# Message products with dense sums, and attention product and scan in ten pieces from PSUM

### What does this kernel compute?

```python
# layer 0: for each edge e, u and w run over MUL = 8, i over 3
x = silu(edge_radial @ W1 + b1); x = silu(x @ W2 + b2); tpw = x @ W3 + b3    # 256 weights
W00, W110, W01, W10 = four 8x8 blocks of tpw
m0 = ALPHA * (einsum('eu,euw->ew', hs_e * sh0, W00)
              + INV_SQRT3 * einsum('eui,ei,euw->ew', hv_e, sh1, W110))
m1 = ALPHA * (einsum('eu,ei,euw->ewi', hs_e, sh1, W01) + einsum('eui,euw->ewi', hv_e * sh0, W10))
agg = segment_sum(concat(m0, m1), dst) / sqrt(16)
x = layernorm(x + h_self + agg)
# layer 1
e = leaky_relu(s_src[src] + s_dst[dst], 0.01)
ex = exp(e - segment_max(e, dst)[dst])
out = segment_sum(x[src] * (ex / segment_sum(ex, dst)[dst]), dst)
x = layernorm(x + out)
```

### Which lines change?

In the message stage the columns of the weights are put in another order, so that both products are written with u innermost and `reduce` reads eight neighbours for each sum; it becomes two instructions. The sums, the edge factors and the messages are held feature by feature, with the edge innermost. ScalarE copies the 24 vector features of the gathered rows of two groups to a dense tile `hv`, which the second product and `bsum` read. In the attention stage the exponent and the product are held in PSUM, the scan reads them there and writes `got` in SBUF, the product is made in four pieces and the scan in six.

```diff
         big = sb("big", [P, TPAD * 4])
-        sh_v = big[:, :].rearrange("p (t k) -> p t k", k=4)
+        sh_v = big[:, :].rearrange("p (c k t) -> p c k t", k=4, t=CT)
...
         rows = sb("rows", [P, SLOTS, GT, XW])
         hid1 = sb("hid1", [P, HC])
         hid2 = sb("hid2", [P, 2, GC])
+        hv = sb("hv", [P, 2, HALF * GT, 3 * MUL])
         bprod = sb("bprod", [P, HALF * GT, 3, MUL])
-        prod_f = sb("prod", [P, 2 * GT * NC * MUL * MUL])
-        prod = prod_f[:, :].rearrange("p (b t j u w) -> p b t j u w", b=2, j=NC, u=MUL, w=MUL)
-        red = sb("red", [P, CT, NC, MUL])
-        tmp = sb("tmp", [P, CT, 3, MUL])
+        PA = GT * MUL * 3 * MUL
+        prod_f = sb("prod", [P, 2 * 2 * PA])
+        prod_a = [prod_f[:, 2 * i * PA:(2 * i + 1) * PA] for i in range(2)]
+        prod_b = [prod_f[:, (2 * i + 1) * PA:(2 * i + 2) * PA] for i in range(2)]
+        red = sb("red", [P, NC, MUL, CT])
+        tmp = sb("tmp", [P, 3, MUL, CT])
...
         ring = prod_f[:, 0:2 * BT * TW].rearrange("p (k t w) -> p k t w", k=2, w=TW)
         score = sb("score", [P, 2, BT])
         diff = sb("diff", [P, 2, BT])
-        acc = [msgs_f[:, i * TW * BT:(i + 1) * TW * BT].rearrange("p (f t) -> p f t", t=BT) for i in range(2)]
-        acc_f = [msgs_f[:, i * TW * BT:(i + 1) * TW * BT] for i in range(2)]
+        got_f = [msgs_f[:, i * TW * BT:(i + 1) * TW * BT] for i in range(2)]
+        got = [a.rearrange("p (f t) -> p f t", t=BT) for a in got_f]
         decay_f = msgs_f[:, 2 * TW * BT:3 * TW * BT]
         decay = decay_f.rearrange("p (f t) -> p f t", t=BT)
         enter1 = sb("enter1", [P, 1])
-        run = sb("run", [P, 2, BT + 1, SW])
+        run_at, run_size = 2 * BT * TW, 2 * (BT + 1) * SW
+        run = prod_f[:, run_at:run_at + run_size].rearrange("p (k t w) -> p k t w", k=2, w=SW)
 
         hid = pb("hid", [P, 2, 512])
         tpw = [pb(f"tpw{i}", [P, 3 * 512]) for i in range(2)]
 
         def tpw_v(b):
             return tpw[b][:, 0:GT * NTP].rearrange("p (t c) -> p t c", t=GT)
+
+        acc_f = [tpw[i][:, 0:TW * BT] for i in range(2)]
+        acc = [a.rearrange("p (f t) -> p f t", t=BT) for a in acc_f]
...
+            def spread_hv(n, it, h, count=HALF):
+                slots, tiles = slice(h * HALF, h * HALF + count), count * GT
+                act.wait_ge(rows_in[h], it * (16 * GT * HALF) + 16 * tiles)
+                act.activation(hv[:, h, 0:tiles, :], rows[:, slots, :, 3 * MUL:].rearrange("p k t c -> p (k t) c"),
+                               ACT.Copy).then_inc(hv_ready, 1)
...
-            def iteration(it, m, before, searching):
+            def iteration(it, m, before, searching, ahead=HALF):
 
                 for k in range(SLOTS):
                     g = it * SLOTS + k
                     hidden(g + 2, k % 2)
+                    if k % HALF == HALF - 1:
+                        h = k // HALF
+                        spread_hv(it * 2 + h + 1, it + 1 if h else it, 1 - h, ahead if h else HALF)
                     if k == 1:
...
             def rows_out(b, k):
                 act.wait_ge(scanned1, b + 1)
-                act.activation(run[:, k, 1:, 0:TW], acc[k].rearrange("p f t -> p t f"), ACT.Copy)\
+                act.activation(run[:, k, 1:, 0:TW], got[k].rearrange("p f t -> p t f"), ACT.Copy)\
                    .then_inc(run_ready, 1)
...
             dve.wait_ge(w3_in, 32)
-            w110 = w3s[:, 0:MUL * MUL]
+            w110 = w3s[:, 0:3 * MUL * MUL].rearrange("p (w u) -> p w u", w=MUL)[:, :, 0:MUL]
             dve.tensor_scalar(w110, w110, 1.0 / 3.0 ** 0.5, None, ALU.mult).then_inc(w3_scaled, 1)
...
             def bsum(n, it, h, count=HALF):
 
-                slots, tiles = slice(h * HALF, h * HALF + count), count * GT
-                dve.wait_ge(rows_in[h], it * (16 * GT * HALF) + 16 * tiles)
+                tiles = count * GT
+                sh1 = sh_v[:, bass.ds(it, 1), 1:4, h * HALF * GT:h * HALF * GT + tiles]
+                dve.wait_ge(hv_ready, n + 1)
                 dve.tensor_tensor(
-                    bprod[:, 0:tiles, :, :],
-                    rows[:, slots, :, 3 * MUL:].rearrange("p k t (i u) -> p (k t) i u", i=3),
-                    sh_v[:, bass.ds(n * (HALF * GT), tiles), 1:4].unsqueeze(3).to_broadcast([P, tiles, 3, MUL]),
+                    bprod[:, 0:tiles, :, :], hv[:, h, 0:tiles, :].rearrange("p t (i u) -> p t i u", i=3),
+                    sh1.rearrange("p o i t -> p (o t) i").unsqueeze(3).to_broadcast([P, tiles, 3, MUL]),
                     ALU.mult).then_inc(bprod_ready, 1)
...
                     dve.wait_ge(b_ready, n + 1)
                 dve.wait_ge(tpw_ready, g + 1)
                 dve.tensor_tensor(
-                    prod[:, b, :, 0:3, :, :],
-                    w[:, :, 0:3 * MUL * MUL].rearrange("p t (c u w) -> p t c u w", c=3, u=MUL),
-                    rows[:, k, :, 0:3 * MUL].rearrange("p t (c u) -> p t c u", c=3).unsqueeze(4)
+                    prod_a[b].rearrange("p (t w u) -> p t w u", t=GT, w=MUL),
+                    w[:, :, 0:3 * MUL * MUL].rearrange("p t (w u) -> p t w u", w=MUL),
+                    rows[:, k, :, 0:3 * MUL].unsqueeze(2).to_broadcast([P, GT, MUL, 3 * MUL]), ALU.mult)
+                tiles = slice(k % HALF * GT, (k % HALF + 1) * GT)
+                dve.tensor_tensor(
+                    prod_b[b].rearrange("p (t i w u) -> p t i w u", t=GT, i=3, w=MUL),
+                    w[:, :, 3 * MUL * MUL:].rearrange("p t (w u) -> p t w u", w=MUL).unsqueeze(2)
                     .to_broadcast([P, GT, 3, MUL, MUL]),
-                    ALU.mult)
-                dve.tensor_tensor(
-                    prod[:, b, :, 3:NC, :, :],
-                    w[:, :, 3 * MUL * MUL:].rearrange("p t (u w) -> p t u w", u=MUL).unsqueeze(2)
-                    .to_broadcast([P, GT, 3, MUL, MUL]),
-                    rows[:, k, :, 3 * MUL:].rearrange("p t (i u) -> p t i u", i=3).unsqueeze(4)
+                    hv[:, k // HALF, tiles, :].rearrange("p t (i u) -> p t i u", i=3).unsqueeze(3)
                     .to_broadcast([P, GT, 3, MUL, MUL]),
                     ALU.mult).then_inc(tpw_used, 1)
 
             def reduce(g, k):
 
+                tiles = slice(k * GT, (k + 1) * GT)
                 dve.wait_ge(tpw_used, g + 3)
-                return dve.tensor_reduce(red[:, k * GT:(k + 1) * GT, :, :].rearrange("p t j w -> p (t j) w"),
-                                         prod[:, k % 2, :, :, :, :].rearrange("p t j u w -> p (t j) w u"), AX, ALU.add)
-
-            def messages(it, m, tile, tiles):
-
-                sh1 = sh_v[:, bass.ds(tile, tiles), 1:4].unsqueeze(3).to_broadcast([P, tiles, 3, MUL])
-                sh0 = sh_v[:, bass.ds(tile, tiles), 0:1].to_broadcast([P, tiles, 4 * MUL])
-                out_t = msgs(m, tiles).rearrange("p d t -> p t d")
+                dve.tensor_reduce(red[:, 0:3, :, tiles].rearrange("p c w t -> p t w c"),
+                                  prod_a[k % 2].rearrange("p (t w c u) -> p t w c u", t=GT, w=MUL, c=3), AX, ALU.add)
+                return dve.tensor_reduce(red[:, 3:NC, :, tiles].rearrange("p i w t -> p t (i w)"),
+                                         prod_b[k % 2].rearrange("p (t i u) -> p t i u", t=GT, u=MUL), AX, ALU.add)
+
+            def messages(it, m, tiles):
+
+                sh_c = sh_v[:, bass.ds(it, 1), :, 0:tiles].rearrange("p o k t -> p (o k) t")
+                sh1 = sh_c[:, 1:4, :].unsqueeze(2).to_broadcast([P, 3, MUL, tiles])
+                sh0 = sh_c[:, 0:1, :].to_broadcast([P, 4 * MUL, tiles])
                 dve.wait_ge(red_ready, it + 1)
-                dve.tensor_tensor(tmp[:, 0:tiles, :, :],
-                                  red[:, 0:tiles, 1, :].unsqueeze(2).to_broadcast([P, tiles, 3, MUL]), sh1, ALU.mult)
-                by_sh0 = red[:, 0:tiles, 2:NC, :].rearrange("p t j w -> p t (j w)")
+                dve.tensor_tensor(tmp[:, :, :, 0:tiles],
+                                  red[:, 1, :, 0:tiles].unsqueeze(1).to_broadcast([P, 3, MUL, tiles]), sh1, ALU.mult)
+                by_sh0 = red[:, 2:NC, :, 0:tiles].rearrange("p j w t -> p (j w) t")
                 dve.tensor_tensor(by_sh0, by_sh0, sh0, ALU.mult).then_inc(scaled, 1)
                 dve.wait_ge(scaled, it + 1)
-                dve.tensor_tensor(out_t[:, :, MUL:].rearrange("p t (i w) -> p t i w", i=3), tmp[:, 0:tiles, :, :],
-                                  red[:, 0:tiles, 3:NC, :], ALU.add)
-                dve.tensor_tensor(out_t[:, :, 0:MUL], red[:, 0:tiles, 0, :], red[:, 0:tiles, 2, :],
+                dve.tensor_tensor(msgs(m, tiles)[:, MUL:, :].rearrange("p (i w) t -> p i w t", i=3),
+                                  tmp[:, :, :, 0:tiles], red[:, 3:NC, :, 0:tiles], ALU.add)
+                dve.tensor_tensor(msgs(m, tiles)[:, 0:MUL, :], red[:, 0, :, 0:tiles], red[:, 2, :, 0:tiles],
                                   ALU.add).then_inc(msgs_ready, 1)
...
                 dve.tensor_tensor(diff[:, 0, :], diff[:, 0, :], top[:, 1:], ALU.subtract)\
```

(50 more changed lines are left out.)

### Where does the old version spend its time?

One profiled execution on the slowest core, in us unless ns is written; L12 is line 12 of the kernel. 1 busy time (PEld: TensorE's weight loads), 2 busy tenths in 40 slices (PEclk: granted clock), 3 DMA queues, 4 the chain that ended last, 5 costly groups with the idle time before them and its releaser, 6 DMA issues.

```text
span 9230.2 us, 44116 instructions
## 1 busy us (share of the span) xinstructions
PE 3114.2 (34%) x8550; PEld 1991.0 (22%) x8550; DVE 5199.4 (56%) x4701; ACT 1820.5 (20%) x2920; POOL 6591.9 (71%) x6664
## 2 busy tenths in 40 slices
PE   6666666666666666776620000000000000000000
PEld 3444444444444444444420000000000000000000
DVE  8999999999999999999941111111111111111112
ACT  2333333323232333222200111110111111111110
POOL 6666666666666666766667777777777777777776
PEclk8777777777777777778755555555555555555555
DMA  2111111111111111111111111111111111111111
GB/s 83 37 39 37 39 37 38 38 37 39 37 39 37 39 37 39 31 32 33 33 26 21 26 26 26 26 26 26 26 26 26 26 26 26 26 26 26 26 26 24
DMA packets 320586, 300.10 MB, mean 33 GB/s; under 512 B 173460, under 2 KB 276999, under 8 KB 319903
## 3 DMA queue, kind: packets, MB, share of 16 engines
q0 software_dynamic: 216352, 159.92, 12.6%
q1 hardware_dynamic: 104220, 140.05, 4.4%
HBM read 188.94 MB, written 110.53 MB: 32 GB/s over the span
## 4 chain that ended last, share of the span: by engine, by line
POOL 46%; issue 30%; DVE 17%; DMA 4%; ACT 2%; POOLq 0%; DVEq 0%; ACTq 0%; PE 0%
POOL prod L309 34%; POOL rows L309 8%; DVE red L659 6%; DMA rows<-in_x_wide,idx 4%; DVE prod L648 3%; DVE prod L642 3%; POOL msgs L309 2%; DVE msgs L693 2%; ACT hid L461 1%; POOL starts L313 1%; POOL dst_row L309 1%; DVE rows L632 1%; ACT hid L455 1%; DVE red L671 0%; DVE bprod L623 0%
## 5 line engine op out<-in xcount | busy, mean ns | idle before, releaser
L309 POOL DMA_INDIRECT prod<-table,idx x3125 | 3182.0, 1018 | 952.3 <-issue 952.3
L309 POOL DMA_INDIRECT rows<-in_x_wide,idx x3126 | 3006.9, 962 | 1033.9 <-issue 931.7
L409 PE MATMUL tpw<-w3s,hid 128*128 128x256 f32 x6252 | 2058.4, 496 | 669.8 <-DVE prod L648 668.4
L659 DVE TENSOR_REDUCE red<-prod 128x288 f32<-128x2304 f32 x521 | 2240.2, 4300 | 4.5
L850 DVE TENSOR_TENSOR score<-prod,big 128x25 f32<-128x25 f32 x125 | 25.8, 206 | 3402.7 <-DMA prod<-table,idx 3402.7
L409 PEld LDWEIGHTS tpw<-w3s,hid 128*128 128x128 f32 x6252 | 1536.2, 254 | 1333.0 <-DVE prod L648 887.9
L430 PE MATMUL hid<-ident,ends 128*33 128x128 f32 x2 | 0.6, 420 | 4126.8 <-DVEq L895 4126.8
L430 PEld LDWEIGHTS hid<-ident,ends 128*33 128x33 f32 x2 | 0.2, 144 | 4126.9 <-DVEq L895 4126.9
L461 ACT ACTIVATE hid<-hid,b2s 64x384 f32<-64x384 f32 x1044 | 600.1, 575 | 1380.0 <-PE hid L398 1366.9
L402 PE MATMUL hid<-hid,w2s 128*128 128x384 f32 x1044 | 544.5, 609 | 799.7 <-ACT hid L455 799.7
L546 ACT ACTIVATE msgs<-diff 128x25 f32<-128x25 f32 x125 | 28.1, 225 | 3445.8 <-DVE diff L869 3445.8
(11 more groups left out here) (141 smaller groups left out, 2250.6 us busy)
## 6 DMA issues: line engine op xcount, KB each, us to landing
scan<-run SPq DMA_DIRECT2D x125, 425.0 KB, 2.7
rows<-in_x_wide,idx POOLq DMA_INDIRECT x3126, 2.4
prod<-table,idx POOLq DMA_INDIRECT x3125, 2.4
scan<-sums SPq DMA_DIRECT2D x130, 384.0 KB, 2.4
rad<-in_radial_t SPq DMA_DIRECT2D x262, 48.0 KB, 1.9
big<-in_sh SPq DMA_DIRECT2D x1, 6250.0 KB
idx<-in_src SPq DMA_DIRECT2D x262, 6.0 KB, 1.7
msgs<-scan,end_i POOLq DMA_INDIRECT x200, 2.4
```

The lines of the kernel that those rows point to most:

```text
L309: return pool.indirect_dma_start(out=dest, out_offset=None, in_=source, in_offset=bass.IndirectOffsetOnAxis(ap=index, axis=0))
L409: mm = pe.matmul(tpw_v(b)[:, t, :], hid2[:, b, at:at + P], w3s[:, :], start=True, stop=True)
L659: return dve.tensor_reduce(red[:, k * GT:(k + 1) * GT, :, :].rearrange("p t j w -> p (t j) w"), prod[:, k % 2, :, :, :, :].rearrange("p t ...
```

### How fast was the old version?

| what | value |
|---|---|
| time, median of 3 runs | 9233.41 us (9233.0 to 9234.86) |
| profiled execution, its own time | 9232.02 us |
| its span in the trace | 9230.2 us |
| busy: VectorE, GpSimd, TensorE, ScalarE | 5199.4, 6591.9, 3114.2, 1820.5 us |
| busy between 2000 and 3000 us: VectorE, GpSimd | 958.12, 668.74 us |
| the chain that ended last, by engine | GpSimd 46%, issue 30%, VectorE 17%, DMA 4%, ScalarE 2% |
| gathers of the message stage (3126) | 3006.9 us busy, 1033.9 us idle before them |
| gathers of the attention stage (3125) | 3182.0 us busy, 952.3 us idle before them |

### Did it help?

Change in run time: -5.2%.

| what | before | after |
|---|---|---|
| time, median | 9233.59 us (9232.76 to 9234.86, 8 runs) | 8754.89 us (8754.05 to 8757.11, 8 runs) |
| span of the profiled execution | 9230.2 us | 8751.2 us |
| VectorE busy | 5199.4 us | 4177.9 us |

The ratio is 0.9482 (95% interval 0.9472 to 0.9492): 479 us less, 15 us outside the range of the prediction.

What follows compares the result with a forecast made beforehand. GpSimd's gathers were taken to bound the message iterations once VectorE's reduction was dense, and to be held less in attention. 9233 - 430 (message) - 200 (attention) = about 8600 us, range 8510 to 8740.

Steps and rivals of the forecast that it cites:

- Message stage, mechanism: Message stage: dense reading cuts VectorE's reduction from 4.3 to 2.7 us per group, so VectorE falls under the gathers.
- the predicted 3.3 us: Message stage: time saved in each of 130 iterations, 430 us in all.
- Message stage, size: Message stage: an iteration falls from 35.7 to 32.4 us, saving 430 us over 130 iterations.
- a remaining wait of about 1 us: Message stage: GpSimd's wait left per iteration after the change, added to 30 us of gathers and 1.25 us for the searched row.
- the limit of the search iterations before: Message stage before the change, with the search: VectorE limits the 35.7 us iteration, busy 958 of 1000 us.
- Attention stage: Attention stage: accumulators in PSUM and short pieces save 1.6 us in each of 125 blocks, 200 us.
- The way to slower: Message stage: reduction stays at 4.3 us, ScalarE's copy adds 390 us; less 200 us in attention, about 9420 us; slower 0.04.
- The other half of that fear: Message stage: the reduction stays at 4.3 us because eight short sums limit it; part of the 9420 us case.

### Why was the prediction right in kind and 155 us off in size?

The measured time is 8754.89 us against 9233.59 us before; 8600 us had been predicted. The main cause of the 479 us is that the gathers on GpSimd set or nearly set the pace of both stages, and the change took VectorE out of their way: its strided sums in the message stage (254 us by the length of the iterations), and its two long instructions with two SBUF operands in the attention stage (224 us by the length of the blocks). What kept the gain 155 us short is above all a wait of GpSimd for a row index that ScalarE forms; with it taken away the kernel took 8535.6 us, 219 us less.

**Message stage, mechanism: right.** The prediction said that reading the products densely takes VectorE's sum from 4.3 to 2.7 us a group and so under the gathers. Measured: 1.349 + 1.344 = 2.69 us. With the sums alone reading with a stride again they took 4.45 us, and the kernel 9060.01 us, 305 us more than with the whole change. One of the 27 iterations without the search fell from 34.17 to 30.73 us, which is what 24 gathers take there, 24 x (0.977 + 0.305) = 30.8 us. That these 27 came out near the predicted 3.3 us is luck: the prediction gave all 130 iterations 35.7 us before and 32.4 us after, as with the search, and for these both were about 1.6 us too high.

As the Trainium skill has it (SBUF — State Buffer, section "Door 1: The DMA port swizzle"), SBUF has lines of 16 bytes and each access that crosses to a new one pays; by that rule a stride of 32 bytes should be slow, and the trace agrees (2.22 against 1.35 us for 1,152 elements).

**Message stage, size: wrong.** The step that failed is the term of "a remaining wait of about 1 us" for the searched row in 103 of the 130 iterations; the prediction gave no row for it. It added 30 us of gathers, 1.25 us for the searched row and this wait to an iteration of 32.4 us (the terms make 32.25). The iteration took 34.13 us: 24 x (0.972 + 0.305) = 30.65 us of gathers, 1.25 us for the searched row with its issue, and 2.24 us of wait for an index from ScalarE. So these iterations gained 1.56 us each and not 3.3 us, and 1.73 x 103 = 178 us are missing. The wait makes 1.24 us of an iteration's shortfall and the gathers 0.65 us (less the 0.15 us by which its own sum was too high), since one in an iteration takes about 1.7 us beside the message sums, which read two SBUF operands.

The index could be formed early, but ScalarE comes to it only after a copy of the message sums that waits for VectorE's last scan, and after two SiLU steps of 1.15 and 0.58 us that follow the copy. Putting that one small instruction ahead of the copy and the steps gave the 8535.6 us, with iterations of 31.91 us: close to what had been forecast for the change itself. No run parts the copy from the two steps.

The prediction also named VectorE as the limit of the search iterations before. The same edit in the kernel before shows that this was so, with the wait on top: its iterations fell from 35.69 to 34.18 us, with VectorE busy 998 of 1000 us, and the kernel from 9224.14 to 9072.92 us. So the change moved these iterations from 34.2 us of VectorE work plus 1.5 us of wait to 31.9 us of gathers plus 2.2 us of wait. Part of the gain was kept back by a wait that was there before.

**Attention stage: right, and slightly better than forecast.** The prediction gave 1.6 us a block and 200 us in all; a block went from 33.01 to 31.22 us, 1.79 us, and 125 x 1.79 = 224 us; the 24 us above the forecast make up for a small part of the 178 us. With the attention half alone undone the ratio to the kernel before was 0.9726 in place of 0.9482, about 225 us. The prediction left open which part does it, PSUM or pieces. Either does nearly all of it: from PSUM in whole instructions the kernel took 8755.41 us, the same; in pieces from SBUF 8777.88 us, 23 us more.

The Trainium skill states (SBUF — State Buffer, section "Who interferes with whom") that a VectorE instruction with two SBUF inputs contends with a GpSimd instruction that reads SBUF, that one with at most one such input, outside VectorE's 2-port modes, does not, and that the port is held for the whole instruction. The gathers, which read their row indices from SBUF, agree: 1.76 and 2.00 us beside whole instructions with two SBUF operands, up to 1.17 us beside pieces, 0.94 us beside a scan of 1.87 us with one operand in PSUM. The same section of the Trainium skill infers that a `tensor_tensor` does not stall the descriptors of a DMA; the 1.76 us here were measured beside one, so for these gathers that does not hold.

**The way to slower did not come.** ScalarE's new copy was feared to lengthen each half iteration by 1.5 us. It takes 0.44 us, and VectorE does wait behind it (222.6 us of 1000), but the copy itself waits for gathered rows (429.4 us of 1000): VectorE had time to spare, and no gather waited for its products. The other half of that fear, sums that stay at 4.3 us, would have made 9420 us by the prediction; with the sums at 4.45 us, the copy and the new attention half, the kernel took 9060.01 us.

### What carries over to other kernels?

When the limiting engine is made faster, look for the waits of the engine that limits next, and follow each to the instruction that ends it: here an index of 0.28 us stood in another engine's order behind a copy that waits for the work just shortened and behind two steps that did not concern it, and it cost 219 us. Where GpSimd gathers set the pace, keep one operand of each long VectorE instruction in PSUM, or cut the instruction into short pieces: here the first alone gave the whole gain of the attention stage, the second all but 23 us. Write a product so that its sum reads neighbours.

### What did the runs show of the hardware that was not expected?

The attention product writes 800 elements at a stride of 25. With its accumulator in SBUF it took 1.68 us, in PSUM 1.00 us (pieces of 200: 606 against 367 ns). One of its inputs moved with the output, so the runs do not part reading from writing; but the addition of 576 message elements also fell from 1.58 to 0.76 us when it wrote neighbours in SBUF. The scan took 1.87 us either way.

Cutting an instruction of 1.7 to 1.9 us with two SBUF operands into pieces of 0.3 to 0.6 us, which follow each other without a gap, let the gathers through with 0.10 to 0.23 us of delay in the block looked at, and with 0.2 us a block on average; two instructions of the message sums of 0.95 and 0.76 us, also back to back, held one by 0.74 us.
